# The steps of a gated recurrence moved into the iterations of a local attention

## The edit

Step n is put into iteration n + 3 of the local attention, and its norm is spread over the iterations before: statistics in n + 1, the root on GpSimd at the start of n + 2, VectorE's application and TensorE's turn and input products in n + 2, state products, three tanh and the cell in n + 3. All three gates and the turned rows of a step share one bank (4). For that the scores and their sums, which had three banks (2, 3, 4), take turns in two (2, 3), so some score products wait for other exponentials than before. Biases are added by ScalarE in the tanh, not by products. The shifted queries move to other memory, and the preparation of positions, scaled weights and biases goes into iterations 0 to 3. Fetches of later weights are put into another order. The last two steps follow the loop.

```diff
 # TensorE, an iteration of the local attention
                     score_turned(b, par, four, 0)
                     score_turned(b, par, four, 1)
-                    score_sums(b, par, four, 0)
                     if left >= 1:
                         score(b + 1, 1 - par, next_four, 1)
+                    if step or b > 2:
+                        state(b - 3, C.step_bank)
+                    score_sums(b, par, four, 0)
                     if later:
                         turn_out(pe, B, b - 1)
                     if left >= 2:
...
                     if left >= 1:
                         score(b + 1, 1 - par, next_four, 3)
+                    if step or b > 1:
+                        turn_step(b - 2, C.step_bank)
                     score_turned(b, par, four, 2)
                     score_turned(b, par, four, 3)
-                    score_sums(b, par, four, 1)
                     if left >= 2:
                         turn_queries(b + 2, par)
+                    score_sums(b, par, four, 1)
                     weigh(b, four, 2)
...
                     if left >= 2:
                         score(b + 2, par, after_four, 0)
+                    if step or b > 1:
+                        inputs(b - 2, C.step_bank)
                     if left >= 3:
                         turn_normed(b + 3)
+                    if not step and b == 1:
+                        pe.wait_ge(P.split, SPLIT_STEPS)
+                        pe.wait_ge(P.shift, 7)
+                        turn_stack(pe, P, K, P.pos, C.step_bank)
 # its new functions
+                def turn_step(n, gate_bank):
+                    wait(pe, C.xn, C.base + n + 1)
+                    wait(pe, C.f, n)
+                    if isinstance(n, int) and n == 0:
+                        wait(pe, P.pos, 4)
+                    pe.transpose(gate_bank[:, 3 * S:4 * S], xn4[:, 0, :], ident).then_inc(C.xnT_ps, 1)
+                def inputs(s, gate_bank):
...
+                    wait(pe, C.xnT, C.base + s + 1)
+                    pe.sem_inc(k0.carry, 1)
+                    for g in range(3):
+                        pe.matmul(gate_bank[:, g * S:(g + 1) * S].unsqueeze(1), wx[:, g, :], seqT[:, at(s), :],
+                                  start=(g == 0), stop=False, skip_group_check=True)
+                def state(s, gate_bank):
+                    wait(pe, C.cell, s + 1)
+                    for g in range(3):
+                        last = pe.matmul(gate_bank[:, g * S:(g + 1) * S], uc[:, g, :], cell2[:, :], start=False, stop=(g == 2),
+                                         skip_group_check=True)
+                    last.then_inc(C.g, 1)
 # VectorE
                     if left >= 1:
                         largest(b + 1, 1 - par, 1)
-                    if later:
+                    if not inside and b < 4:
+                        [prepare_positions, prepare_shift_rows, prepare_steps, prepare_biases][b]()
+                    if inside or b > 0:
                         normalise(dve, B, b - 1)
...
                     if left >= 2:
                         key_rest_of(b + 2, par)
-                    if later:
+                    if inside or b > 1:
+                        step_apply(b - 2, par)
+                    if inside or b > 0:
                         residual_y(dve, B, b - 1)
+                    if inside or b > 2:
+                        cell(b - 3)
                     if left >= 1:
                         largest(b + 1, 1 - par, 3)
                         place_max(b + 1, 1 - par)
...
                     if left >= 3:
                         ln_apply(dve, B, b + 3, b + 3)
+                    if inside or b > 0:
+                        step_stats(b - 1, 1 - par)
                     if left >= 2:
                         largest(b + 2, par, 0)
 # ScalarE
                     if left >= 2:
                         save_kv(b + 2, par)
                         save_q(b + 2, par)
+                    if not isinstance(b, int) or b > 2:
+                        squash_gates(b - 3, C.step_bank)
                     if later:
                         save_attnT(act, B, b - 1)
...
                     exps_turned(b, 2)
                     exps_turned(b, 3)
+                    if not isinstance(b, int) or b > 1:
+                        save_step(b - 2, C.step_bank)
                     exps_sum(b, 1)
...
+                def squash_gates(s, gate_bank):
+                    wait(act, C.g, s + 1)
+                    wait(act, C.fresh, s)
+                    for g in range(3):
+                        last = act.activation(gates[:, g, :], gate_bank[:, g * S:(g + 1) * S], ACT.Tanh, bias=gate_bias[:, g:g + 1], scale=1.0)
+                    last.then_inc(C.f, 1)
 # GpSimd
                 def body(b, four, left):
                     par = four % 2
+                    if not isinstance(b, int) or b > 1:
+                        step_root(b - 2)
 # banks
-        B.score_bank, B.sum_bank, B.out_bank, B.ln_bank, B.head_bank = bank[2:4], bank[4], bank[5], bank[6], bank[7]
+        B.turned_bank, B.out_bank, B.ln_bank, B.head_bank = bank[2:4], bank[5], bank[6], bank[7]
+        B.score_bank, B.sum_bank = [bank[2], bank[3], bank[3], bank[2]], [bank[2], bank[3]]
+        C.step_bank, C.last_banks = bank[4], [bank[2], bank[3]]
```

More of the change, by code:

```diff
@@ L969, in query_parts, with step_root @@
                                        in1=part_slots(par, LEFT_SLOTS, 1)[:, :, 0, :], op=ALU.subtract).then_inc(B.split, 1)
+                def step_root(n):
+                    wait(pool, C.var, C.base + n + 1)
+                    wait(pool, C.xn, C.base + n)
+                    pool.tensor_tensor(out=rstd4[:, 0:1], in0=vareps4[:, 0:1], in1=minus_half[:, 0:1], op=ALU.pow).then_inc(C.rstd, 1)
                 def body(b, four, left):
                     par = four % 2
+                    if not isinstance(b, int) or b > 1:
+                        step_root(b - 2)
                     if left >= 2:
@@ L992, in cross_attention @@
                 body_quads(pool, body)
+                step_root(NB - 2)
+                step_root(NB - 1)
             cross_attention()
[L996 to L1002, removed]
             def relative_attention():
@@ new lines, in step_apply, with cell @@
+                def step_apply(n, par):
+                    wait(dve, C.rstd, C.base + n + 1)
+                    wait(dve, C.xnT_ps, C.base + n)
+                    dve.tensor_scalar(xn4[:, 0:1, :], X[:, at(n), :], meanvar4[:, par, 0, 0:1], rstd4[:, 0:1],
+                                      ALU.subtract, ALU.mult).then_inc(C.xn, 1)
+                def cell(s):
+                    wait(dve, C.f, s + 1)
+                    dve.scalar_tensor_tensor(out=keep[:, :], in0=gates[:, 0, :], scalar=1.0, in1=cell2[:, :],
+                                             op0=ALU.add, op1=ALU.mult).then_inc(C.keep, 1)
+                    dve.scalar_tensor_tensor(out=fresh[:, :], in0=gates[:, 1, :], scalar=1.0, in1=gates[:, 2, :],
+                                             op0=ALU.add, op1=ALU.mult).then_inc(C.fresh, 1)
+                    wait(dve, C.fresh, s + 1)
+                    dve.scalar_tensor_tensor(out=cell2[:, :], in0=keep[:, :], scalar=0.5, in1=fresh[:, :],
+                                             op0=ALU.mult, op1=ALU.add).then_inc(C.cell, 1)
@@ new lines, in prepare_shift_rows @@
+                def prepare_shift_rows():
+                    for i in range(3):
+                        dve.wait_ge(P.shift, 2 * (i + 1))
+                        dve.tensor_copy(stacks[:, K, :, USED + i:USED + i + 1], ms[:, 0:H].unsqueeze(2)).then_inc(P.shift, 1)
+                        if i < 2:
+                            dve.wait_ge(P.shift, 2 * i + 3)
+                            dve.tensor_tensor(ms[:, 0:H].unsqueeze(2), ms[:, 0:H].unsqueeze(2),
+                                              stacks[:, K, :, USED + i:USED + i + 1], ALU.subtract).then_inc(P.shift, 1)
+                    dve.wait_ge(P.split, 1)
+                    dve.tensor_tensor(kn2[:, :, :], staged[:, K, :, :], part_slots(K, RIGHT_SLOTS, 0)[:, :, 0, :], ALU.subtract).then_inc(P.split, 1)
+                    dve.wait_ge(P.split, 2)
+                    dve.tensor_copy(part_slots(K, RIGHT_SLOTS, 1), kn2[:, :, :].unsqueeze(2).broadcast_to([S, H, RIGHT_SLOTS[1][1], HD]))\
+                       .then_inc(P.split, 1)
+                    dve.wait_ge(P.split, 3)
+                    dve.tensor_tensor(part_slots(K, RIGHT_SLOTS, 2)[:, :, 0, :], kn2[:, :, :], part_slots(K, RIGHT_SLOTS, 1)[:, :, 0, :],
+                                      ALU.subtract).then_inc(P.split, 1)
@@ L1305, in cross_attention @@
                 normalise(dve, B, NB - 1)
+                step_apply(NB - 2, 0)
+                cell(NB - 3)
                 residual_y(dve, B, NB - 1)
+                step_stats(NB - 1, 1)
+                step_apply(NB - 1, 1)
+                cell(NB - 2)
+                dve.wait_ge(B.again_ps, NB)
```

(126 more changed lines are left out.)

203 lines of the change are left out of this document (99 added, 104 removed).

## What the kernel has to compute

```python
x = x + attention(_layernorm(x))
x = x + _L0_xattn_ref(_layernorm(x), ctx_1024, Wq, Wkv, Wc, 64)   # local attention, batch by batch
x = x + _L0_ffn_ref(_layernorm(x), wf, uf, bf, wi, ui, bi, wc, uc, bc, wo, uo, bo, in_c)
x = x + relative_attention(_layernorm(x))
...
# inside _L0_ffn_ref: a scan over the 32 batches; rows and columns stay as they are
def step(c, xt):
    ft = sigmoid(xt @ wf.T + c @ uf.T + bf)
    it = sigmoid(xt @ wi.T + c @ ui.T + bi)
    gt = tanh(xt @ wc.T + c @ uc.T + bc)
    return ft * c + it * gt
h = tanh(einsum('tbi,oi->tbo', x, wo) + c_final @ uo.T + bo)
```

## Baseline

| | kernel before |
|---|---|
| median of 3 runs | 1281.31 us |
| the profiled execution's own time | 1284.06 us |
| its span | 1282.3 us |
| local attention, residual of the last batch ends | 605.25 us |
| recurrence, last cell ends | 685.42 us |
| 320 to 420 us (local attention): TensorE, VectorE, ScalarE, GpSimd busy | 81.56, 72.18, 76.03, 26.25 us of 100 |
| 600 to 680 us (mostly recurrence): the same | 63.64, 49.72, 22.68, 8.07 us of 80 |
| granted TensorE clock in these two stretches | 1.00 and 0.91 of full speed |

### Its profile

How to read it: one execution, slowest core, us unless ns; L and a number is a source line. 1 busy time by engine, 2 the same in 40 slices (tenths; PEclk the granted TensorE clock), 3 DMA queues, 4 the chain that set the end, 5 groups by cost and what they waited for, 6 DMA issues and landing times. The chain is left out here.

```text
span 1282.3 us, 39851 instructions
## 1 busy us (share of the span) xinstructions
PE 1053.4 (82%) x11977; PEld 695.8 (54%) x11993; DVE 925.4 (72%) x3470; ACT 809.5 (63%) x1649; POOL 555.1 (43%) x835
## 2 busy tenths in 40 slices
PE   3788888865878888786797789988987749999998
PEld 1455555542444444443684466666665535666665
DVE  3699999944777777775564388988888657777764
ACT  2699999953777777775232588888886323333331
POOL 6799999912222222220111488777777600000000
PEclk9899999995999999999899899999998779999999
DMA  6200000002000000000220488888886440000000
GB/s 200 60 11 9 10 8 8 2 10 58 2 2 0 0 0 0 0 1 12 60 60 24 124 249 248 247 247 244 249 247 195 113 132 6 13 9 9 8 9 17
DMA packets 109892, 93.08 MB, mean 73 GB/s; under 512 B 9386, under 2 KB 107956, under 8 KB 109540
## 3 DMA queue, kind: packets, MB, share of 16 engines
q1 hardware_dynamic: 108740, 91.44, 24.2%
q10 hardware_dynamic: 1056, 0.48, 0.1%
HBM read 53.88 MB, written 38.01 MB: 72 GB/s over the span
## 5 line engine op out<-in xcount | busy, mean ns | idle before, releaser
L601 PE MATMUL psum<-identb,stacks 128*128 128x128 bf16 x1800 | 137.8, 224 | 46.8 <-DVE stacks L1253 13.2
L905 POOL TENSOR_TENSOR rr<-ms_eps,minus_half 128x32 f32<-128x32 f32 x31 | 168.5, 5436 | 13.3 <-DVE ms_eps L1107 12.6
L1243 DVE TENSOR_REDUCE rowmax<-psum 128x4 f32<-128x768 f32 x128 | 123.0, 961 | 57.2 <-PE psum L2244 57.2
L601 PEld LDWEIGHTS psum<-identb,stacks 128*128 128x128 bf16 x1800 | 110.9, 100 | 80.2 <-issue 36.3
L1444 DVE CUSTOM_DVE_ANT_0 summed<-psum,pos_score 128x128 f32<-128x128 f32 x512 | 118.0, 286 | 29.8 <-PE psum L2446 19.8
L2034 ACT ACTIVATE pos_rows<-psum 128x512 f32<-128x512 f32 x72 | 43.0, 597 | 138.9 <-PE psum L2630 131.2
L389 POOL TENSOR_TENSOR rstd<-vareps,minus_half 128x4 f32 (+1 forms) x16 | 16.8, 1050 | 251.6 <-DVE vareps L380 227.9
L2488 PE MATMUL psum<-consts,summed 128*128 128x128 f32 x512 | 85.3, 291 | 28.7 <-DVE summed L1450 28.0
L1920 ACT ACTIVATE probsT<-psum 128x512 f32<-128x512 f32 x128 | 76.7, 599 | 44.7 <-PE psum L696 25.0
L960 POOL TENSOR_TENSOR rest<-staged,stacks 128x128 f32<-128x128 f32 x32 | 13.6, 426 | 207.5 <-ACT stacks L584 207.5
L1450 DVE TENSOR_TENSOR summed<-summed,topmost 128x512 f32<-128x512 f32 x128 | 94.6, 739 | 3.4
(11 more groups left out here) (338 smaller groups left out, 2795.2 us busy)
## 6 DMA issues: line engine op xcount, KB each, us to landing
skew<-pos_rows SPq DMA_DIRECT2D x128, 258.0 KB, 3.4
pos_score<-skew SPq DMA_DIRECT2D x128, 256.0 KB, 3.8
ctxT<-in_ctx_dram SPq DMA_DIRECT2D x1, 2048.0 KB, 8.3
yT<-in_ctx_dram SPq DMA_DIRECT2D x32, 64.0 KB, 1.9
ctxT<-in_ctx_dram SPq DMA_DIRECT2D x32, 64.0 KB, 1.8
out_dram<-X SPq DMA_DIRECT2D x8, 256.0 KB, 2.3
hidden<-in_x_dram SPq DMA_DIRECT2D x27, 64.0 KB, 1.8
pos_rows<-in_ctx_dram SPq DMA_DIRECT2D x25, 64.0 KB, 1.9
```

Of the source, the lines that this page charges most:

```text
L601: last = pe.transpose(turned[:, t, :], stacks[:, which, 2 * t:2 * t + 2, :].rearrange("s h k -> s (h k)"), identb[:, :])
L905: pool.tensor_tensor(out=rr[:, par, :], in0=ms_eps[:, :], in1=minus_half[:, :], op=ALU.pow).then_inc(A.rr, 1)
L1243: dve.tensor_reduce(rowmax[:, par, PT * r:PT * r + PT].rearrange("s (h b) -> s b h", b=2), B.max_space, AX.X, ALU.max, negate=True).then_i ...
```

## On the chip

Run time went up by 1.2%.

The changed kernel takes 1297.62 us, the median of 4 runs (1295.36 to 1299.62), against 1281.27 us before: 1.0119 times the time, 95% interval 1.0102 to 1.0137, or 16 us slower. The profiled execution was the fastest of the four: 1295.36 us, span 1293.5 us. The trace of the kernel before is of an execution of 1284.06 us, 2.8 us above its median. So the two traces lie 11.3 us apart, and the other 5 of the 16.3 us are in no trace.

The account below looks back on a forecast made before the run. Bound: a chain through all engines in program order, no engine full. Added 67.5 us over 27 iterations, about 4 at the ends and 7 for preparation, together 78.5 against 73.7 removed: 1286 us, range 1260 to 1304.

Parts of the forecast that it names:

- 73.7 us are removed: Separate recurrence of 80.2 us goes; only the last batch's step, an estimated 6.5 us, stays behind the loop.
- An iteration grows by 2.5 us: Local attention loop: added step work lengthens each iteration by about 2.5 us, 67.5 us over 27 full iterations.
- less a little overlap: Local attention iteration: unsized deduction from the added parts before the total of about 2.5 us.
- State products move the projection by 0.9: TensorE in the loop: 0.94 us of state products per step stand ahead of the projection, delaying it about 0.9.
- Inputs ahead of the normed turn: 0.4: TensorE: 0.92 us of input products ahead of the normed rows' turn; an idle gap takes about half, leaving 0.4.
- Application, turn and second turned scores: 1.1: Behind the key rest, VectorE's norm, TensorE's turn and scores put some 1.1 us more ahead of the second exponentials.
- Cell level with that: VectorE: the cell's three operations of 0.29 us delay only the last maximum, which comes out about level.
- Ends and preparations: 4 and 7 us: Shortened iterations at the loop's ends cost about 4 us; preparing positions, weights and biases in iterations 0 to 3 about 7.
- Last cell 4.8 us later: Net of the move: 78.5 us added against 73.7 removed, nearly 5 us slower.
- The way to the other side: The loop's idle time takes more of the added work: iteration near 10.7 us, 1.5 more, kernel 1259 us.

## Looking back

### Why the forecast direction held and the size did not

Forecast was 1286 us, slower by 4.7; measured 1297.6, slower by 16.3, inside the stated range of 1260 to 1304.

**Main cause.** The recurrence held 80.2 us of its own and 73.6 of them went away, 6.6 staying as the last step. But the local attention's loop became 78.3 us longer, so the last cell came 4.7 us later. An iteration of the loop is a chain through all engines, in which the step's operations stand in series: 2.06 us more at the full clock (9.20 to 11.26), 56 us over 27 iterations. The lower TensorE clock adds about 11 (with TensorE's wait filled by idle products the kernel took 11.3 us less and the mean iteration 11.36 instead of 11.77 us). The other 11 or so lie at the loop's ends. Behind the recurrence the first sum of the relative attention lost another 6.7 us. 4.8 of them are SyncE's register loads: with the loads put ahead of SyncE's wait the way from the last cell to the first sum fell from 49.02 to 44.20 us (42.32 before). The rest is TensorE's clock again, 0.67 in the 6 us behind the last cell, 1.00 before. Of the kernel's time the moved loads alone gave 3.3 us back, which is within the noise, and 6.3 us, clear of it, where TensorE's wait was filled as well. With both undone the kernel takes 1280.05 us, 0.9982 of the kernel before. So the move itself is worth next to nothing, and the clock and the loads make the loss. The traces hold 11.3 of the 16.3 us; the other 5 are in no trace.

Step by step:

- *73.7 us are removed.* Right: 80.2 less 6.6 measured, 6.5 estimated.
- *An iteration grows by 2.5 us.* The forecast's parts, 0.9, 0.4 and 1.1, make 2.4, and "less a little overlap" less than that; 2.5 does not follow from them. The mean grew by 2.49, but of other parts: 2.06 on the chain and 0.4 from the clock, for which the forecast had no term. Its chain was 0.4 too long, and that the sum came out is luck.
- *State products move the projection by 0.9.* It moved by 0.76. But with TensorE's wait filled and only a third of the step's products it still moved by 0.70, since the score sums then wait for the first exponentials in the bank they now share. The change puts the state products into a wait that one bank fewer makes anyway. Forecast was one cause where there are two, each hidden behind the other.
- *Inputs ahead of the normed turn: 0.4.* Measured 0.10; the products fill the wait for the saving nearly whole. This term was mis-sized.
- *Application, turn and second turned scores: 1.1.* The size is right: 1.22 from key rest to the next saving, and ScalarE waits 2.19 us ahead of the second exponentials. But this path does not set it alone: with the turn freed from VectorE's application the iteration fell by only 0.11 us at full clock (11.25 to 11.14).
- *Cell level with that.* Right, by the same 0.11 us. With application and cell behind the last maximum as well (a kernel that leaves the normed input out of its steps) 0.86 of the 1.22 us went. The projection came 0.35 later, so the iteration fell by 0.4 more, to 10.75; the clock was full, and the kernel took 1272.1 us, 10 us below the kernel before, with as many operations on every engine. What holds the other 0.36 us was not tested.
- *Ends and preparations: 4 and 7 us.* What is left of the 78.3 us, less 56 and 11, is 11. It is a remainder; the two terms were not measured, and the forecast gives no row for them.
- *Last cell 4.8 us later.* Measured 4.7, with the luck told above. The forecast stopped here.
- *Left out: what the recurrence hid on SyncE.* 31 fetches and 25 register loads stand between the end of the local attention and the first transfer of the position scores, 48.7 us in all. Before, they were through when the first scores were saved. In the changed kernel the scores were ready at 721.55 us and left at 732.25; the first sum came at 739.13 instead of 727.74, 11.4 us later, of which 4.7 are the late end of the recurrence, 4.8 the loads and 1.9 the lower clock behind the last cell.
- *The way to the other side*, an iteration of 10.7 us and 1259 us: the loop reached 10.75 us with the step's VectorE operations behind the last maximum, and the last cell came 25.2 us earlier than in the kernel before. But SyncE's 48.7 us still stood behind the loop, the first sum came only 12.0 us earlier, and the kernel took 1272.

What stays open: how much of the 0.76 us the shared bank alone makes, which parts the remainder of 11 us has, and the 5 us by which the medians lie further apart than the two traces.

### What to carry to other kernels

Moving a stage into the idle time of another loop pays by the slack on that loop's chain, not by the idle shares of its engines: here TensorE, ScalarE and VectorE were idle for 18%, 24% and 28% of the loop, and the chain still grew by 2.06 us an iteration, against the 2.3 us that the removed stage had cost per batch (73.6 us over 32 batches). Where the data allow it, put a moved operation behind the last operation of its engine that others wait for (here that gave 25 us, in a kernel that leaves the normed input out), and look at what the removed stage had been hiding on the queues. Where a move puts a new wait of TensorE into every iteration, look at the granted clock of the loop too: here it cost 11.3 us beside the wait's own length.

### What the runs showed of the hardware

With a new wait of 0.97 us in every iteration TensorE's granted clock was 0.91 to 0.95 between 320 and 620 us, falling to its lower level of 1.2 GHz (0.50) in many iterations, though not in each; the loop before, with no wait of TensorE over 0.5 us from 320 to 570 us, had 1.00. With that wait turned into two of 0.68 and 0.80 us it was 0.93 from 420 to 620 us, after 1.00 from 362 to 396 us with the same waits. With three products of constants put into the wait it was 1.00 from 420 to 620 us, and the kernel took 11.3 us less; it was 1.00 there too with no product added and no wait over 0.4 us.

On SyncE 25 register loads filled most of the 14.2 us between its last fetch (718.03) and its next transfer (732.25), an estimated 0.55 us each at most (13.9 us from the fetch's end, by 25). With the loads put ahead of SyncE's wait, the transfer left 0.18 us behind the first saved scores (720.64 to 720.82).

Tanh and exponentials took turns in every iteration without a table load in the trace; the Trainium skill, ScalarE: Activation LUTs, Table sets, puts both in one set, and the trace agrees.
